# ScalarE subtracts the middle sum of the decay, VectorE bounds both ends in one pass per direction

**Profiler page.** How to read it: one execution, slowest core, us unless ns; L and a number is a source line. 1 busy time by engine, 2 the same in 40 slices (tenths; PEclk the granted TensorE clock), 3 DMA queues, 4 the chain that set the end, 5 groups by cost and what they waited for, 6 DMA issues and landing times. The chain is left out here.

```text
span 1171.3 us, 20944 instructions
## 1 busy us (share of the span) xinstructions
PE 959.8 (82%) x8787; PEld 737.4 (63%) x8787; DVE 675.3 (58%) x1282; ACT 507.4 (43%) x666; POOL 416.2 (36%) x307
## 2 busy tenths in 40 slices
PE   4888888888887888887888973048999999999995
PEld 3445566445675445675445753037998998989985
DVE  5764688865689945788945763024444444444440
ACT  2257742158551347441358430024445354354350
POOL 2110010540010720011710012566867767768314
PEclk9987998899989898997999995559999999999998
DMA  7000022000012000012000011231615425335113
GB/s 218 1 0 3 2 64 73 0 1 3 23 43 72 1 2 2 24 42 72 2 1 2 23 34 40 73 108 37 140 42 108 128 37 124 81 67 139 22 18 36
DMA packets 48931, 55.93 MB, mean 48 GB/s; under 512 B 7633, under 2 KB 44486, under 8 KB 48710
## 3 DMA queue, kind: packets, MB, share of 16 engines
q1 hardware_dynamic: 32454, 37.67, 10.3%
q0 software_dynamic: 16384, 16.92, 8.6%
HBM read 36.49 MB, written 18.09 MB: 47 GB/s over the span
## 5 line engine op out<-in xcount | busy, mean ns | idle before, releaser
L1452 POOL DMA_INDIRECT out<-added,now_dest x64 | 134.2, 2097 | 69.1 <-DVE added L1594 53.2
L1478 PE MATMUL unit<-dn_hi,hid_hi 128*128 128x256 f32 x512 | 146.6, 286 | 0.0
L1480 PE MATMUL unit<-dn_hi,hid_lo 128*128 128x256 f32 x512 | 144.9, 283 | 0.0
L1479 PE MATMUL unit<-dn_lo,hid_hi 128*128 128x256 f32 x512 | 144.9, 283 | 0.0
L1611 DVE TENSOR_TENSOR hid_lo<-wide,hid_hi 128x1024 fp32r<-128x1024 f32 x64 | 78.3, 1225 | 106.0 <-ACT hid_hi L1545 106.0
L1544 ACT ACTIVATE wide<-unit 128x1024 f32<-128x1024 f32 x64 | 65.8, 1029 | 122.2 <-PE unit L1470 117.8
L1468 PE MATMUL unit<-rows_hi,up_hi 128*128 128x512 f32 x256 | 100.9, 394 | 4.4 <-ACT hid_hi L1545 2.9
L1340 POOL MEMSET kf<- 128x1024 f32 x4 | 3.8, 952 | 274.1 <-PE bank L627 274.1
L1469 PE MATMUL unit<-rows_lo,up_hi 128*128 128x512 f32 x256 | 100.6, 393 | 0.0
L1470 PE MATMUL unit<-rows_hi,up_lo 128*128 128x512 f32 x256 | 100.4, 392 | 0.0
L430 PE MATMUL unit<-mixed,mat_t 128*128 128x512 f32 x192 | 92.6, 639 | 7.7 <-DVE kb L1115 4.2
(11 more groups left out here) (242 smaller groups left out, 2195.9 us busy)
## 6 DMA issues: line engine op xcount, KB each, us to landing
up_stage<-w_gate SPq DMA_DIRECT2D x8, 1024.0 KB, 5.6
dn_stage<-w_down SPq DMA_DIRECT2D x8, 1024.0 KB, 10.5
x_in<-x SPq DMA_DIRECT2D x4, 1024.0 KB, 5.5
out<-xb SPq DMA_DIRECT2D x4, 1024.0 KB, 4.5
tokens<-xn SPq DMA_DIRECT2D x4, 1024.0 KB, 4.6
decay<-mask SPq DMA_DIRECT2D x4, 616.0 KB, 4.3
q_wide<-mats SPq DMA_DIRECT2D x8, 256.0 KB, 6.8
out<-v_pad SPq DMA_DIRECT2D x1, 1024.0 KB, 7.2
```

What stands on the lines that cost most here:

```text
L1452: pool.indirect_dma_start(out, bass.IndirectOffsetOnAxis(now_dest[k][:, t:t + 1], 0), added[k][:, t, :], None, compute_op=ALU.add).then_in ...
L1478: pe.matmul(o, hi, dn_hi[k][:, f, :], start=f == 0 and t == 0, stop=False, skip_group_check=True)
L1479: pe.matmul(o, hi, dn_lo[k][:, f, :], start=False, stop=False, skip_group_check=True)
L1480: return pe.matmul(o, lo, dn_hi[k][:, f, :], start=False, stop=f == NF - 1, skip_group_check=True)
```

**Timings so far.**

| what | value |
|---|---|
| time, median of 3 runs | 1183.42 us (1180.03 to 1193.21) |
| the profiled execution | 1173.1 us, span 1171.3 us |
| TensorE busy | 959.8 us (82%) |
| VectorE busy | 675.3 us (58%) |
| ScalarE busy | 507.4 us (43%) |
| GpSimd busy | 416.2 us (36%) |
| mean granted clock of TensorE | 0.911 |

**Reference program.**

```python
def _lion_attention(r, k, v, w):
    Tn = r.shape[2]
    cs = jnp.cumsum(w, axis=2)
    cs_b = cs - w
    shift_f = cs[:, :, Tn // 2:Tn // 2 + 1, :]
    shift_b = cs_b[:, :, Tn // 2:Tn // 2 + 1, :]
    cf = jnp.clip(cs - shift_f, -60.0, 60.0)
    cb = jnp.clip(cs_b - shift_b, -60.0, 60.0)
    A_f = jnp.einsum('bhik,bhjk->bhij', r * jnp.exp(cf), k * jnp.exp(-cf))
    A_b = jnp.einsum('bhik,bhjk->bhij', r * jnp.exp(-cb), k * jnp.exp(cb))
    idx = jnp.arange(Tn)
    lower = idx[:, None] >= idx[None, :]
    A = jnp.where(lower, A_f, A_b)
    return jnp.einsum('bhij,bhjk->bhik', A, v)

w = time_decay + jnp.tanh(xw @ time_decay_w1) @ time_decay_w2
y = _lion_attention(to_h(r), to_h(k), to_h(v), -jnp.exp(to_h(w)))
```

**Change tried.** ScalarE forms `middle - ps` for each direction and chunk, after its exponentials of the decay (first direction) and after the first value copy (second direction). VectorE bounds each direction in one pass of 2048 columns per partition. As the sign of the centred sum is turned, the signs of the four exponentials are turned too. Two semaphores are new, and the bound of each direction is announced by itself.

```diff
+        sums_ready, centred_sums = sem("decay_sums_ready"), sem("decay_sums_centred")
...
+                def centred(i):
+
+                    for c in range(NC):
+                        if i == 0:
+                            act.wait_ge(sums_ready, b * NC + c + 1)
+                        at = 1 - i
+                        a = act.activation((cf, cb)[i][:, c, :], ps[:, c, at:S + at], ACT.Identity,
+                                           bias=ps[:, c, MID + at:MID + at + 1], scale=-1.0)
+                    a.then_inc(centred_sums, 1)
+
                 for i in range(2):
+                    centred(i)
                     u = unit_is_full(act, b, f"v{i}")
...
                     for k in range(2):
                         a = act.copy(half[:, :, :, k, k * HD:(k + 1) * HD], full[:, :, :, k, :])
                     a.then_inc(drains(b, f"v{i}"), 1)
-                act.wait_ge(clip_ready, b + 1)
-                for dst, src, sign in ((kf, cf, 1.0), (kb, cb, -1.0), (qf, cf, -1.0), (qb, cb, 1.0)):
+                for dst, src, sign in ((kf, cf, -1.0), (kb, cb, 1.0), (qf, cf, 1.0), (qb, cb, -1.0)):
+                    if src is not dst:
+                        act.wait_ge(clip_ready, b * 2 + (1 if src is cf else 2))
                     act.activation(dst[:], src[:], ACT.Exp, scale=sign).then_inc(exp_ready, 1)
...
                     dve.tensor_tensor_scan(ps[:, c, 1:S + 1], cv["ones"][:, 0:1].broadcast_to([P, S]), ew[:, c, :],
-                                           0.0, ALU.mult, ALU.add)
+                                           0.0, ALU.mult, ALU.add).then_inc(sums_ready, 1)
                 add_inputs(K)
-                for c in range(NC):
-                    dve.tensor_scalar(cf[:, c, :], ps[:, c, 1:S + 1], ps[:, c, MID + 1:MID + 2], -CLIP, ALU.subtract, ALU.max)
-                    dve.tensor_scalar(cb[:, c, :], ps[:, c, 0:S], ps[:, c, MID:MID + 1], -CLIP, ALU.subtract, ALU.max)
-                dve.drain()
-                dve.tensor_scalar(cf[:], cf[:], CLIP, None, ALU.min)
-                dve.tensor_scalar(cb[:], cb[:], CLIP, None, ALU.min).then_inc(clip_ready, 1)
+                for i, a in enumerate((cf, cb)):
+                    dve.wait_ge(centred_sums, b * 2 + i + 1)
+                    dve.tensor_scalar(a[:], a[:], -CLIP, CLIP, ALU.max, ALU.min).then_inc(clip_ready, 1)
                 scale(b, R)
```

**After the run.** Change in run time: -1.0%.

| | time | ratio to the kernel before |
|---|---|---|
| before | 1182.1 us, median of 6 | |
| after | 1171.76 us (1167.98 to 1179.75), median of 6 | 0.9895, 95% interval 0.9847 to 0.9943 |
| after, repeated beside the experiments | 1171.2 us (1166.01 to 1176.05), median of 10 | 0.9945, 95% interval 0.9917 to 0.9974 |

What follows compares the result with a forecast made beforehand. VectorE was taken to bound each batch's head and TensorE what follows; 1.8 us saved in each of four batches, 7.2 us, took 1183.4 to 1176.2 us. The prediction was 1176.5 us, range 1169 to 1184.

Steps and rivals of the forecast that it cites:

- VectorE sets the pace until the receptance products start, and 1.8 us of what it sheds arrives: Head of each batch: VectorE delays TensorE's receptance and gate run; shedding load starts that run 1.8 us earlier.
- The load taken off: VectorE, each batch's head: four passes of 0.75 us and about 0.1 us of drain go, 3.1 us less.
- the 1.8 us: Start of TensorE's long receptance and gate run: 1.8 us earlier per batch, four times, 7.2 us.
- the end of the second bound: VectorE, last batch: second bound ends near 573.2 us instead of near 575.1, 1.9 us earlier.
- The idea behind it: Last batch's head: VectorE waits about 0.8 us for ScalarE's centring; key products begin about 1.0 us later.
- The key products do not become the bound: Last batch's head: key products end near 580.5 us, just as VectorE comes to the second of them.
- Behind the receptance products TensorE is the bound and the shift passes through: After the long run starts: TensorE is the bound, so the 7.2 us shift reaches the routing and the experts.
- The sum: Whole kernel: 1.8 us per batch, four times, is 7.2 us less; 1183.4 - 7.2 = 1176.2 us.
- its first term: Heads of the four batches: VectorE's shed load starts the long TensorE run 1.8 us earlier each, 7.2 us.
- The forecast's way to a slower kernel: Head: centring nearer 2 us, key products the new wait, about 1 us longer per batch, 1187.5 us; slower by over 1%: 0.04.

**Why the prediction came out right in its sum, and where a step failed.**

The time fell from 1182.1 to 1171.8 us in one comparison (ratio 0.9895, interval 0.9847 to 0.9943) and from 1178.3 to 1171.2 us in a second with more executions (0.9945, 0.9917 to 0.9974); 7.2 us less was forecast, by the load that VectorE sheds in the head of each of the four batches, with no term for GpSimd or for TensorE's clock. **The main cause is VectorE's load in the head of each batch:** with four passes of the old form and width put back on VectorE between the two bounds, their results unused, and everything else of the change kept, the kernel took 1180.0 us (1179.3 without the longest of ten executions), as long as before (ratio 1.003, 0.9996 to 1.0064).

- *VectorE sets the pace until the receptance products start, and 1.8 us of what it sheds arrives.* Right. From the first wide addition to the receptance products it took 17.07 us before and 15.09 us after, 2.0 us less in each of the four batches, 7.9 us in all. The load taken off was put at 3.1 us a batch and was 2.7, as passes in a row start every 0.66 us and not every 0.75; the 1.8 us did not rest on it, but on the end of the second bound. The idea behind it held as well: VectorE waits 0.74 us for ScalarE's second centring (0.8 forecast), a centring pass costs 1.15 us (1.1 taken), and the key products start 0.84 us later, counted from the end of the second scan (5.33 against 4.49 us; 1.0 forecast). The key products do not become the bound.
- *Behind the receptance products TensorE is the bound and the shift passes through.* This is the step that failed, in two ways that nearly cancel: TensorE was the bound behind the start of the receptance products in the old kernel, but in the new one it waits for GpSimd, and its own time for the same products changed.
  - *A new wait.* In batches 1 to 3 the gate products wait for GpSimd, which does its additions for the gate only behind 16 scatters. GpSimd used to be ready 1.8 to 3.0 us ahead of TensorE. In the last batch TensorE now comes 3.7 us earlier, counted from the end of the second scan (2.0 us by VectorE, 1.7 us by the clock), and GpSimd 0.6 us later; TensorE stands still for 2.3 us in each of the three batches, 6.9 us in the profile. Moving those additions ahead of the last four of the 16 scatters took the wait away and made the changed kernel 5.0 us faster (1166.3 against 1171.2 us), while the same move in the old kernel changed nothing (1178.6 against 1178.3 us, ratio 0.9997).
  - *A fuller clock.* Before, TensorE ran the 32 receptance and gate products at a granted clock of 0.84 to 0.90, in 15.3 to 16.5 us, after two idle times a little ahead of them, of 2.36 and 0.90 to 1.11 us. After, the first of these is 0.48 us (the second is 1.12), the clock is 1.00 and the products need 13.8 us where nothing holds them up. With the four passes back on VectorE, the idle time of 2.29 to 2.35 us, the clock of 0.84 to 0.89 and the 15.4 to 16.5 us all came back. In all six traces the clock goes with this idle time: it is 0.83 to 0.91 in the 12 windows behind 2.29 to 2.36 us, and 1.00 in the 12 behind 0.48 us. That the idle time is the cause is argued from this; neither it nor the clock was changed by itself in any run. In batches 1 to 3 the 4.6 us that the clock gives back go into the wait for GpSimd, as the low clock was in the receptance products, ahead of that wait.
- *The sum.* Over the four batches the traces give 7.9 us from VectorE, 7.3 us from the clock (15.25, 15.29, 15.51 and 16.47 less 13.81 us), and 7.7 us lost again with GpSimd's wait (three times 16.36 less 13.81 us): 7.5 us together. The forecast of 7.2 us thus had its first term right, but it was luck that the sum came out: two terms of opposite sign, each about as large as the first, were missing and cancelled. In a second profile of the changed kernel, where two of the three waits were only 1.03 us, the same sum is 10.1 us.
- *The forecast's way to a slower kernel* was that ScalarE's passes slide the value copies and the key products into a new wait. It did not come: with ScalarE's new order and VectorE's old load, the stretches from the first wide addition to the key transposes were as long as before (130.6 against 130.8 us in four batches).

The spans of the two profiles (1171.3 and 1172.4 us) do not show the gain, since their other stretches differ too, at other granted clocks: from 147 to 205 us the clock was 0.92 before and 0.84 after, but 0.91 in the second profile of the changed kernel. What part of the 3 us between the two timed comparisons is chance was not settled; their intervals overlap from 0.9917 to 0.9943. How much of the shift passes through the rest of the kernel was not measured apart from the total time. The forecast time itself, 1176.5 us, lies 4.7 us above the measured 1171.8 us; it was counted from a median of three executions (1183.4 us) that lay above those of more executions (1182.1 and 1178.3 us); its sum gives 1176.2 us, and no reason was given for the other 0.3.

**What to carry to other kernels.**

Ask of work that is taken from the pace-setting engine not only what it saves up to the next wait, but who else feeds the next stage: here GpSimd's queue, which had 1.8 to 3.0 us to spare, became a wait of 2.3 us when TensorE came 3.7 us earlier, and had to be reordered to get the rest of the gain. Moving a pass to an engine on which it costs half as much again (1.15 against 0.75 us) paid here, where that engine had idle time at that point and its second result held VectorE up by only 0.74 us. When a profile's total moves the other way than the timed runs, compare the stretches that the change touches.

**What was not expected of the hardware.**

Where an idle time of TensorE was 0.48 instead of 2.36 us, the 32 matmuls a little behind it took 13.8 us instead of 15.3 to 16.5, at a granted clock of 1.00 instead of 0.84 to 0.90. The difference lay in the first half of them: 0.81 in the last batch before, in 8.8 us instead of 7.1, and 1.00 in the second half.

GpSimd's scatters are not of equal length. Timeline of the kernel after, last batch:

```profile
577.42 2.29 DVE L1104 TENSOR_TENSOR mixed<-mixed,xt 128x2048 f32<-128x2048 f32 x1
577.64 2.90 POOL L1329 DMA_INDIRECT table<-entry,slot_u  x1 [0.30 <-issue]
...
580.85 0.96 POOL L1329 DMA_INDIRECT table<-entry,slot_u  x1 [0.30 <-issue]
```

Timeline of the kernel before, last batch:

```profile
577.83 2.29 DVE L1091 TENSOR_TENSOR mixed<-mixed,xt 128x2048 f32<-128x2048 f32 x1
...
578.76 2.19 POOL L1319 DMA_INDIRECT table<-entry,slot_u  x1 [0.30 <-issue]
```

The issue of a scatter that starts inside a wide addition of VectorE takes 2.12 to 2.91 us in the six traces, and the next one here 0.96 us. All 36 such scatters end after the addition: 24 of them 0.83 us after it (580.54 against 579.71 us above, 580.95 against 580.12 in the kernel before), the other 12 1.26 us. The addition has two inputs in SBUF, and the scatter takes its slots from SBUF. The Trainium skill ("SBUF — State Buffer", section "Who interferes with whom") says that a VectorE instruction with two inputs in SBUF contends with a GpSimd instruction that reads SBUF, over a pair of ports that the two engines share. The trace agrees in that the scatters end at one of two fixed times after the addition, whether they start 0.2 or 0.9 us into it; no run here took the addition away from beside one. Scatters longer than 0.96 us are part of what makes GpSimd late for the gate: the 16 of a batch take 26.3 to 26.4 us in the profile of the kernel after (25.9 before), where an estimate from 0.96 us and the 0.30 us between two of them is 20.2 us.
